# Four attention weights, a gate and a context: the largest value over 128 partitions by TensorE instead of GpSimd

### What is the reference?

```python
def reference(x, ctx_1024, Wq, Wk, Wv, Wo, gate_w, w1, w2):
    x = x + _L0_xattn_ref(_layernorm(x), ctx_1024, ctx_1024, Wq, Wk, Wv, Wo)
    x = x + _L0_ffn_ref(_layernorm(x), gate_w, w1, w2)
    return x

# inside _L0_xattn_ref: the three projections, blockwise softmax(q k^T / 4) v, then Wo
h = (x @ W.T).reshape(B, S, NUM_HEADS, HEAD_DIM)
# inside _L0_ffn_ref: softmax of x @ gate_w, the top two of 8 experts, gelu(x @ w1) @ w2
```

### Which lines change?

The two reductions of the first block leave GpSimd; the one of the routing block stays there. In their place TensorE transposes the column or columns of `absmax` to a row in a PSUM bank, VectorE takes the row's maximum, and TensorE multiplies it with ones so that all 128 partitions hold it. For five tensors VectorE first puts the five maxima on the diagonal of a 5x5 tile. VectorE then copies the product from PSUM to `gmax`.

On TensorE the transposition for the weights stands ahead of the weights' own transposes, and the product after the first weight's. For the context both stand after the first group's query projection, and ahead of its key projection.

```diff
@@ VectorE
                 nc.vector.tensor_reduce(absmax[:, WG:WG + 1], gst, AX.XY, ALU.max,
                                         apply_absolute_value=True).then_inc(w_absmax, 1)
+                dve.wait_ge(w_max_T, 1)
+                nc.vector.tensor_reduce(w_max, psb[0][0:5, 0:P], AX.X, ALU.max).then_inc(w_max_set, 1)
+                dve.wait_ge(w_max_set, 1)
+                nc.vector.tensor_scalar(w_diag, identf[0:5, 0:5], w_max, None, ALU.mult).then_inc(w_diag_set, 1)
                 statistics(Group(0, 0))
                 dve.wait_ge(w_gmax, 1)
+                nc.vector.tensor_copy(gmax[:, 0:5], psb[1][:, 0:5]).then_inc(gmax_set, 1)
+                dve.wait_ge(gmax_set, 1)
                 link = pow2_scales(dve, 0, 5, wchain, None)
...
                 nc.vector.tensor_reduce(absmax[:, CTX:CTX + 1], cmax, AX.X, ALU.max).then_inc(ctx_absmax, 1)
+                dve.wait_ge(ctx_max_T, 1)
+                nc.vector.tensor_reduce(ctx_max, psb[7][0:1, 0:P], AX.X, ALU.max).then_inc(ctx_max_set, 1)
                 dve.wait_ge(ctx_gmax, 1)
+                nc.vector.tensor_copy(gmax[:, CTX:CTX + 1], psb[6][:, 0:1]).then_inc(gmax_set, 1)
+                dve.wait_ge(gmax_set, 2)
                 link = pow2_scales(dve, CTX, CTX + 1, cchain, None)
@@ GpSimd
+                nc.gpsimd.memset(onesf, 1.0).then_inc(ones_row, 1)
...
-                pool.wait_ge(w_absmax, 2)
-                nc.gpsimd.partition_all_reduce(gmax[:, 0:5], absmax[:, 0:5], P, bass.bass_isa.ReduceOp.max)\
-                    .then_inc(w_gmax, 1)
...
-                    if gr.o == -1:
-                        pool.wait_ge(ctx_absmax, 1)
-                        nc.gpsimd.partition_all_reduce(gmax[:, CTX:CTX + 1], absmax[:, CTX:CTX + 1], P,
-                                                       bass.bass_isa.ReduceOp.max).then_inc(ctx_gmax, 1)
@@ TensorE
                 pe.wait_ge(ident_done, 2)
+                pe.wait_ge(w_absmax, 2)
+                nc.tensor.transpose(psb[0][0:5, 0:P], absmax[:, 0:5], identf[:, :]).then_inc(w_max_T, 1)
                 pe.wait_ge(weights_in, 64)
                 for n in range(4):
...
                     last.then_inc(weights_T, 1)
+                    if n == 0:
+                        pe.wait_ge(ones_row, 1)
+                        pe.wait_ge(w_diag_set, 1)
+                        nc.tensor.matmul(psb[1][:, 0:5], onesf[0:5, :], w_diag, start=True, stop=True).then_inc(w_gmax, 1)
...
                         project(4, WQ, inT[:, gr.par, 0]).then_inc(q_mm, 1)
+                        if gr.o == 0:
+                            pe.wait_ge(ctx_absmax, 1)
+                            nc.tensor.transpose(psb[7][0:1, 0:P], absmax[:, CTX:CTX + 1], identf[:, :]).then_inc(ctx_max_T, 1)
+                            pe.wait_ge(ctx_max_set, 1)
+                            nc.tensor.matmul(psb[6][:, 0:1], onesf[0:1, :], ctx_max, start=True, stop=True).then_inc(ctx_gmax, 1)
                         pe.wait_ge(c_split, g + 1)
```

More of the change, by code:

```diff
@@ L217, in build @@
         inT = carve(2 * 2 * 2 * EC * 512, F16).rearrange("p (u w s c n) -> p u w s c n", u=2, w=2, s=2, c=EC)
+        onesf = carve(P, F32)
+        w_max, w_diag, ctx_max = carve(1, F32)[0:5, :], carve(5, F32)[0:5, :], carve(1, F32)[0:1, :]
         qk = beside(2 * 2 * EC * 512, F16).rearrange("p (w s c n) -> p w s c n", w=2, s=2, c=EC)
@@ L221, in build @@
          q_mm, k_mm, v_mm, q_hi, k_hi, v_hi, q_split, k_split, v_split, st_q, st_k, st_v, ones_set, bn_done,
-         c_copied) = sems(
+         c_copied, ones_row, w_max_T, w_max_set, w_diag_set, ctx_max_T, ctx_max_set, gmax_set) = sems(
             "mv_done", "sd_done", "rstd_done", "nmr_done", "xh_done", "xh_hi", "xh_split", "x_T", "c_T", "x_split",
             "c_hi", "c_split", "q_mm", "k_mm", "v_mm", "q_hi", "k_hi", "v_hi", "q_split", "k_split", "v_split",
-            "st_q", "st_k", "st_v", "ones_set", "bn_done", "c_copied")
+            "st_q", "st_k", "st_v", "ones_set", "bn_done", "c_copied",
+            "ones_row", "w_max_T", "w_max_set", "w_diag_set", "ctx_max_T", "ctx_max_set", "gmax_set")
         class Group:
```

### What does the profiler show before the change?

One profiled execution on the slowest core, in us unless ns is written; L12 is line 12 of the kernel. 1 busy time (PEld: TensorE's weight loads), 2 busy tenths in 40 slices (PEclk: granted clock), 3 DMA queues, 4 the chain that ended last, 5 costly groups with the idle time before them and its releaser, 6 DMA issues. The chain is left out here.

```text
span 900.1 us, 26847 instructions
## 1 busy us (share of the span) xinstructions
PE 710.9 (79%) x9768; PEld 622.2 (69%) x9769; DVE 590.4 (66%) x1532; ACT 490.7 (55%) x767; POOL 359.9 (40%) x346
## 2 busy tenths in 40 slices
PE   2488875889999994442599999999999999999910
PEld 2255544777888883442598989898989898989910
DVE  4566645778998896779765656565656565554547
ACT  2478844778888884977544444344434344333300
POOL 1122205778888885420233333233323332333200
PEclk8689996999999996555799999999999999999965
DMA  9334445777889870224513122141414111111059
GB/s 298 122 125 135 144 145 149 177 167 148 179 179 186 176 177 1 94 94 147 164 48 125 64 94 88 35 143 39 140 38 140 35 45 44 47 46 40 21 197 362
DMA packets 124575, 107.99 MB, mean 120 GB/s; under 512 B 57741, under 2 KB 112015, under 8 KB 124528
## 3 DMA queue, kind: packets, MB, share of 16 engines
q1 hardware_dynamic: 117712, 89.68, 35.7%
q0 software_dynamic: 6816, 17.71, 6.2%
HBM read 77.73 MB, written 30.54 MB: 120 GB/s over the span
## 5 line engine op out<-in xcount | busy, mean ns | idle before, releaser
L1479 ACT ACTIVATE phase_region<-bank,zero,s_pre 128x512 f32<-128x512 f32 x142 | 110.4, 778 | 220.9 <-PE bank L1412 220.9
L1412 PE MATMUL bank<-phase_region,expert_weights 128*128 128x128 f16 x3408 | 204.8, 220 | 2.7 <-ACT phase_region L1471 1.6
L1434 PE MATMUL bank<-expert_weights,phase_region 128*128 x1704 | 203.8, 278 | 0.3
L1412 PEld LDWEIGHTS bank<-phase_region,expert_weights 128*128 x3408 | 198.7, 98 | 5.1 <-issue 3.1
L1434 PEld LDWEIGHTS bank<-expert_weights,phase_region 128*128 128x128 f16 x1704 | 166.6, 100 | 22.2 <-issue 0.9
L1364 POOL DMA_INDIRECT expert_out<-beside_region,attn_weights x71 | 71.8, 1011 | 267.9 <-DVE beside_region L1493 256.4
L694 POOL TENSOR_TENSOR phase_region<-phase_region 128x1024 f16<-128x1024 f32 x64 | 136.5, 2133 | 35.5 <-ACT phase_region L813 33.8
L1507 DVE TENSOR_SCALAR phase_region<-phase_region,s_hid 128x512 f16<-128x512 f32 x142 | 69.1, 486 | 88.3 <-ACT phase_region L1479 88.0
L1509 DVE SCALAR_TENSOR_TENSOR phase_region<-phase_region,s_hid 128x512 f16<-128x512 f32 x142 | 106.7, 751 | 5.1
L736 DVE TENSOR_REDUCE bank<-bank 128x8 f32<-128x512 f32 x128 | 85.0, 667 | 26.3 <-ACT beside_region L807 17.1
L794 ACT ACTIVATE phase_region<-bank,pbias,s_attn 128x512 f32<-128x512 f32 x128 | 91.4, 759 | 4.1 <-PE bank L851 4.0
(11 more groups left out here) (191 smaller groups left out, 1011.1 us busy)
## 6 DMA issues: line engine op xcount, KB each, us to landing
expert_weights<-in_L_ffn_w_dram SPq DMA_DIRECT2D x32, 1024.0 KB, 6.1
qk_split<-beside_region SPq DMA_DIRECT2D x64, 128.0 KB
phase_region<-qk_split SPq DMA_DIRECT2D x64, 128.0 KB, 3.2
expert_weights<-expert_out SPq DMA_DIRECT2D x8, 1024.0 KB, 13.4
v_split<-beside_region SPq DMA_DIRECT2D x8, 544.0 KB, 3.1
beside_region<-v_split SPq DMA_DIRECT2D x64, 68.0 KB, 4.8
residual<-in_x_dram SPq DMA_DIRECT2D x4, 1024.0 KB, 11.7
expert_weights<-in_ctx_dram SPq DMA_DIRECT2D x4, 1024.0 KB, 12.6
```

The lines of the kernel that those rows point to most:

```text
L1412: last = nc.tensor.matmul(psb[tile.par * NQ + q][:, (f % SQ) * SLOTS:(f % SQ + 1) * SLOTS], w1_tile(e, a, c, f), xT[:, tile.par, 2 * s + c ...
L1434: last = nc.tensor.matmul(psb[4 + tile.par][:, 0:E], hid[:, tile.par, s, f, :], w2_tile(e, a, f), start=(n == 0), stop=(n == len(OUTPUT_TE ...
L1479: nc.scalar.activation(gel[:, q], psb[tile.par * NQ + q][:, :], ACT.Gelu, bias=zero1[:, :], scale=s_pre[:, :]).then_inc(gel_done, 1)
```

### How fast was the old version?

| what | before |
|---|---|
| median of three executions | 901.84 us |
| the profiled execution's own time | 901.85 us |
| its span in the profile | 900.1 us |
| mean granted clock of TensorE | 0.89 of full speed |
| busy: TensorE, VectorE, ScalarE, GpSimd | 79%, 66%, 55%, 40% |
| the first reduction on GpSimd | 17.01 to 17.40 us |
| the second reduction on GpSimd | 34.33 to 34.71 us |

### What did the forecast say?

A chain of waits through all engines in the first 40 us was taken to set the projections' start. Earlier weights, mostly given back at the context, left about 1.5 us off 901.84 us: 900.3 us, range 897.5 to 903.2 us.

### Did it help?

Run time stayed within half a per cent, down by 0.49%.

The changed kernel takes 898.91 us (median of ten executions) against 903.24 us of the kernel before beside it (its first three had given 901.84 us): a ratio of 0.9951, 95% interval 0.9929 to 0.9973. It is faster by 4.4 us, with an interval of 2.4 to 6.4 us (the ratio and its bounds times 903.24 us).

What follows compares the result with a forecast made beforehand.

Steps and rivals of the forecast that it cites:

- ScalarE up by 3.6 us: First block: with the weights' maximum ready before 15.25 us, ScalarE scales the weights about 3.6 us earlier than at 18.92 us.
- most of GpSimd's extra 1.9 us gone: First block: GpSimd takes up normalized rows 1.9 us late, at 26.30 us; most of this delay was expected to go.
- 3.6 to 5.4 us forecast: First query projection: expected to start 3.6 to 5.4 us earlier than 32.48 us.
- the price of the reduction: GpSimd's idle times of 7.91 us and 7.10 us, taken for the price of switching to the reduction and back.
- Most of it given back by the context's place: Context's transpose waits until the 5.04 us query projection ends, at 32.1 or 33.9 us, giving back most of the gain.
- between 1.4 us earlier and 0.4 us later: Context's scale: ready at 33.9 to 35.7 us, against about 35.3 us before.
- TensorE's spacing: Changed spacing of TensorE's work: may add or take a microsecond.
- The slower way: First reduction's 7.10 us start-up passes to the one at 426.11 us, delaying experts' scales 4.5 us: 905.5 us; slower by over 0.5%: 0.06.

### Why was the prediction right in its range and too small in its size?

- **Main cause.** GpSimd's reduction of the weights' maxima held back the first block: it ended at 17.40 us, though its inputs were there at 9.73 us, and GpSimd started its next split only at 26.30 us, 1.9 us after that split's input. On TensorE and VectorE the maximum is there at 13.58 us and GpSimd takes up the split at once; the first query projection starts at 26.82 us and not at 32.48 us. Most of this the context's maximum gave back, as it waits behind that projection: 1.83 us were left at the context's scale, and TensorE's clock added 1.37 us. With one reduction left on GpSimd at that place, its result unused, the changed kernel took 908.65 us, 0.55% more than the kernel before (904.51 us beside it).
- **ScalarE up by 3.6 us, and most of GpSimd's extra 1.9 us gone.** ScalarE was to scale the weights earlier, and GpSimd to take up its split without most of a delay of 1.9 us. Right: ScalarE started 3.80 us earlier and GpSimd took up its split 0.08 us after its input, for 5.66 us at the query projection, a little above the 3.6 to 5.4 us forecast. The idle time read as the price of the reduction was that: with the unused reduction the split waited 7.3 us for nothing else. The Trainium skill (GPSIMD Engine Reference, section 2.1, Instruction dispatch) says that the first call of a freshly loaded GpSimd kernel pays an instruction-memory load of about 6 us that no instruction in the profile shows. The idle times of 5.9 to 8.3 us here are near it in size; here GpSimd's next subtraction behind a reduction paid too, while a copy between the two started at once, and the second reduction paid again. That a load of code fills them is not shown by the trace itself.
- **Most of it given back by the context's place.** On TensorE the context's maximum has to wait until the first query projection ends. Right in mechanism, and just outside the forecast in size: the scaling of the context was to come between 1.4 us earlier and 0.4 us later and came 1.83 us earlier. The projection ended near 31.8 us, not at 32.1 us at the earliest, and the small operations from there to the scale took 1.6 us, not 1.8 us. With the same product moved ahead of the projection the context was scaled at 30.52 us and not at 33.59 us. With the context's move alone the context was scaled 6.5 us later than before, 4.2 us of it by the wait for the projection, and the kernel took 910.45 us, 0.6% more than before.
- **TensorE's spacing, "a microsecond" either way.** This term was left without a sign, and it is the step that failed in size. With the key projection later and slow (5.3 us at a granted clock of 0.50, so 1.2 GHz), TensorE was idle for 1.75 us, not 4.36 us, ahead of the second group's transposes. These and the value products ran at 1.00 (2.4 GHz) in 1.07 and 2.79 us instead of 1.89 and 4.22 us: 1.37 us off the chain. In all eight traces these transposes took 1.07 us where TensorE had been idle for 0.90 to 1.75 us ahead of them, and 1.89 us where it had been idle for 2.09 to 4.36 us. Sixteen products put into that idle time in the kernel before gave 1.39 us. The Trainium skill (TensorE: Matmul & The Clock Gate, Part 1) describes a clock that is halved by default and released by activity, and the two levels in the rows agree. The last value projection took 1.26 us less in the trace after; as it ran at the fast pace in six of eight traces, with and without the change, this part is not put down to the change.
- **The sum.** The forecast was 1.5 us off 901.84 us; measured were 4.4 us off 903.24 us (interval 2.4 to 6.4 us). In the two traces 1.83 us (scale), 1.37 us (clock) and 1.26 us (last value projection) make the 4.46 us by which the attention block starts earlier. The change may also gain more at the scale than these two traces show: in another trace of the same first 42 us of the kernel before, GpSimd's reduction came 1.74 us later and the context was scaled at 36.78 and not at 35.42 us, 3.2 us later than the 33.59 us of the changed kernel.
- **Luck.** The 1.5 us are the early end of the forecast's own sum, whose middle is 0.5 us. The time was missed by 1.4 us (898.91 against 900.3 us), but the gain by 2.9 us. The difference hides in the kernel before, whose median rose from 901.84 to 903.24 us with more executions. Counted from 901.84 us the range reached a gain of 4.3 us, which is about what was measured, and the ratio of 0.9951 lies barely within 0.5%.
- **The slower way** was that GpSimd's start-up of 7.10 us ahead of its first reduction passes to the reduction that stays near 420 us. It didn't show: GpSimd is idle for 28.21 us ahead of it and starts it 0.14 us after its inputs, as before. Its price doesn't add up either: 4.5 us on top of the 900.3 us forecast make 904.8 us, not 905.5 us, and no row gives 4.5 us of the 7.10 us. What does move there was not foreseen: the idle time between that reduction and the first gather for the experts is 3.3 us with one or three reductions in the program and 5.7 to 5.8 us with two. The change goes from three to one and pays nothing.
- **Open.** With the weights' reduction alone moved, the first block is 2.3 us shorter than with the whole change, but the kernel took 901.26 us (ratio 0.9967). That program has two reductions, so that 2.4 us more pass from the last of them to the end. Its attention block also took 3.7 us more. Over the eight traces the attention block takes 214.7 to 219.0 us in code that is the same, and no cause of this was isolated. So it is not settled which place of the context's reduction is best for the whole time.

### What carries over to other kernels?

Look at the idle time of GpSimd on both sides of a `partition_all_reduce`, not at its 0.4 us of busy time: where its engine has work soon after, the way over TensorE (here 1.7 us from transpose to product, with small operations of VectorE between) can free both. Then place the transposed maximum in TensorE's program by when its input arrives, since behind a 5 us projection it gave back most of what was won here. An experiment that puts back one of two such reductions can shift idle time far behind them, so compare the later blocks too. Where a chain moves by a few microseconds, read the granted clock of the stretches after it as well.

### What did the runs show of the hardware that was not expected?

- GpSimd's unexplained idle time counts from its own preceding instruction and not from its inputs. The second reduction started 5.92 us after the split's end in the kernel before (28.41 to 34.33 us) and 6.16 us after it with the weights' move alone (22.46 to 28.62 us), so there it cost only 1.4 us after the maxima instead of 3.05 us.
- That idle time differs from execution to execution: 7.10 and 8.17 us ahead of the first reduction with the same code on GpSimd in front of it.
- The number of reductions in the program shows 400 us later. GpSimd's idle time between its last reduction and the first gather for the experts is 3.31 or 3.32 us in the five traces with one or three reductions and 5.74 to 5.76 us in the three with two. In those three TensorE waits for the gather's transfer, and the experts' first products start 1.5 to 2.0 us later. The cause is not shown.
- The Trainium skill (GPSIMD Engine Reference, section 4.1, Engine selection) names GpSimd for reductions along the partitions. For the weights' five columns of 128 values the runs of this case decide for TensorE: 908.65 us with a reduction kept on GpSimd at that place (904.51 us of the kernel before beside it), 898.91 us without it (903.24 us beside it). For the context's one column they don't decide: 901.26 us with it on GpSimd (904.51 us beside it), and the first block was 2.3 us shorter so.
- A VectorE operation on 128x5 values took 0.92 us (L192) in the changed kernel instead of 0.17 us while GpSimd copied 128x1024 values from 13.89 to 14.93 us; in the kernel before, the same happened to L189 (0.98 us).
